# Attention scores, shifted scores and positions in two tiles of 64 rows, in a two-layer decoder on 8 cores

### What does this kernel compute?

```python
# attention 0 (x with itself)
scores = einsum('bhtd,bhsd->bhts', q, k) / sqrt(8)
attn = einsum('bhts,bhsd->bhtd', softmax(scores), v)
# attention 1 (y with ctx, relative positions, mask)
scores1 = einsum('bhqd,bhkd->bhqk', q + r_w_bias, k)
rel = (pos_enc[0] @ Wk + bk).reshape(256, 16, 8).transpose(1, 0, 2)
scores2 = rel_shift(einsum('bhqd,hkd->bhqk', q + r_r_bias, rel))
scores = where(mask == 1, -1e9, (scores1 + scores2) / sqrt(128))
out = einsum('bhqk,bhkd->bhqd', softmax(scores), v) @ Wo + bo
# rel_shift: pad one column on the left, read the rows as (k + 1, q), drop the first, read as (q, k)
# attention 2 (y with ctx, additive bias) has the form of attention 0
```

### What was edited?

The key stacks hold two copies instead of four: copy e keeps heads e and 2 + e of the group (`mask` by block number modulo 2). A matmul takes 64 rows of the query stack and of a copy, rows 64p to 64p + 63, at `tile_position=(64 * p, 0)`, and so reads head 2p + e alone. `scores` and `positions` go through the two tiles in turn. `shifted` becomes one call for each pair of heads p, four matmuls in one tile. The statements of TensorE, ScalarE, VectorE and GpSimd are put in another order, and most `keep_warm` calls are replaced by `fill` calls in other places; the order of stores and loads on the DMA queue stays.

```diff
-        k_stack = [sb(f"k_stack{i}", [128, HG, G, T], F16) for i in range(4)]
+        k_stack = [sb(f"k_stack{i}", [128, 2, G, T], F16) for i in range(4)]
...
             def key_stack(i, b):
                 pool.wait_ge(S[f"k{i}_all"], b + 1)
-                for j in range(HG):
+                for j in range(2):
                     pool.tensor_scalar(k_stack[i][:, j, 2 * b:2 * b + 2, :], k_all[:, i % 2, 2 * b:2 * b + 2, :],
                                        head_mask[:, j:j + 1], head_ones[:, j:j + 1], ALU.mult, ALU.add
                                        ).then_inc(S[f"k{i}_stack{b}"], 1)
...
# TensorE, scores
-                for p in range(2):
-                    if n == CROSS0 and s:
-                        pe.wait_ge(S["summed"], (s - 1) * HG + 2 * p + 2)
-                    for j in (2 * p, 2 * p + 1):
-                        last = pe.matmul(ps[:, 2 * (s % turns) + p, (j % 2) * T:(j % 2) * T + T],
-                                         q_stack[:, n, u, g, :], k_stack[i][:, j, g, :], start=True, stop=True)
-                    last.then_inc(S["scores"], 1)
+                if n == CROSS0 and s:
+                    pe.wait_ge(S["summed"], s * HG)
+                for e in range(2):
+                    for p in range(2):
+                        rows = slice(64 * p, 64 * p + 64)
+                        last = pe.matmul(ps[:, 2 * (s % turns) + p, e * T:e * T + T], q_stack[rows, n, u, g, :],
+                                         k_stack[i][rows, e, g, :], start=True, stop=True, tile_position=(64 * p, 0))
+                        if e:
+                            last.then_inc(S["scores"], 1)
...
-            def shifted(n, s, pairs=(0, 1)):
+            def shifted(n, s, p):
+                rows = slice(64 * p, 64 * p + 64)
...
-                    for j in (2 * p, 2 * p + 1):
-                        for c in range(QT):
-                            last = pe.matmul(shifted_place(p, j, c),
-                                             k_stack[KEYS_OF[n]][:, j, g, HALF * c:HALF * c + HALF],
-                                             q_max[:, s, :], start=n != CROSS0,
+                for e in range(2):
+                    for c in range(QT):
+                        last = pe.matmul(shifted_place(p, 2 * p + e, c),
+                                         k_stack[KEYS_OF[n]][rows, e, g, HALF * c:HALF * c + HALF],
+                                         q_max[rows, s, :], start=n != CROSS0,
...
-            def positions(u, g, p):
+            def positions(u, g, pairs=(0, 1)):
...
-                for j in (2 * p, 2 * p + 1):
-                    last = pe.matmul(ps[:, bank + p, (j % 2) * T:(j % 2) * T + T], q_stack[:, 3, u, g, :],
-                                     k_stack[K_REL][:, j, g, :], start=True, stop=True)
-                last.then_inc(S["x2"], 1)
+                for e in range(2):
+                    for p in pairs:
+                        rows = slice(64 * p, 64 * p + 64)
+                        last = pe.matmul(ps[:, bank + p, e * T:e * T + T], q_stack[rows, 3, u, g, :],
+                                         k_stack[K_REL][rows, e, g, :], start=True, stop=True, tile_position=(64 * p, 0))
+                        if e:
+                            last.then_inc(S["x2"], 1)
...
# TensorE's order, between the two layers
-            keep_warm(13, TAIL)
             turn_x(1)
             f0_gate(1)
             f0_up(1)
-            select_y()
             turn_h(0)
+            pe.wait_ge(S["ho"], (QT + 1) * (CROSS0 + 1))
+            fill(2)
             f0_down(0)
+            project_y()
+            turn_h(1)
             pe.wait_ge(S["v_ready"], 3)
-            fill(1)
-            keep_warm(4, TAIL)
+            fill(2)
...
-            keep_warm(13)
+            select_y()
+            pe.wait_ge(S["v_ready"], 3)
+            fill(4)
             pe.wait_ge(S['ema_out'], 1)
             pe.transpose(ps[:, 2, 0:HALF], ema_out[:, HALF * 0:HALF * 0 + HALF], ident).then_inc(S['ema_back'], 1)
-            keep_warm(9)
...
# GpSimd's order, first half
             key_stack(K_SELF, 1)
+            key_stack(K_REL, 0)
             key_stack(K_REL, 1)
-            key_stack(K_REL, 0)
...
-            key_stack(K_CROSS0, 0)
...
             root(0, 0)
-            weights_grid(0)
-            key_stack(K_CROSS0, 1)
...
+            key_stack(K_CROSS0, 0)
+            key_stack(K_CROSS0, 1)
+            weights_grid(0)
...
# VectorE's order, self attention
             maxima(SELF, 4)
-            weights_scales(0)
-            weights_steps(0)
             maxima(SELF, 5)
...
             queries_lo(0)
+            take_positions(0)
+            weights_steps(0)
+            take_positions(1)
             weights_scales(1)
-            take_positions(0)
-            take_positions(1)
...
# constants
-    mask = (p[:, None] // BLOCK == np.arange(HG)[None]).astype(np.float32)
+    mask = (p[:, None] // BLOCK % 2 == np.arange(2)[None]).astype(np.float32)
```

More of the change, by code:

```diff
@@ L265, in _ @@
         def _(sp):
[L266 to L274, removed]
             def store(u, g):
@@ L295, in load @@
                              ).then_inc(S[f"rel_in{u}{g}"], 16)
[L298 to L303, removed]
+            for t, src, loaded in (
+                    (in_a[:, :], a["in_a"], "ld_a"),
+                    (c16[:, :, :], a["c16"], "ld_c16"), (columns[:, :], a["columns"], "ld_columns"),
+                    (in_x[:, :], a["in_x"], "ld_x"),
+                    (mask_all[:, :], a["mask_BxS2_ik0"].to_broadcast((128, T)), "ld_mask"), (x_tok[:, :, :], a["x"].rearrange("t p f -> p t f"), "ld_xtok"),
+                    (w_ffn[:, :], a["w_ffn"], "ld_f0"), (rows[:, :], a["rows"], "ld_rows"),
+                    (bo_all[:, :], a["L0_xattn_bo"].to_broadcast((128, D)), "ld_bo"),
+                    (in_y[:, :], a["in_y"], "ld_y"), (w12[:, :, :], a["w12"], "ld_f1")):
+                sp.dma_start(t, src).then_inc(S[loaded], 16)
+            store(0, 0)
+            store(0, 1)
+            load(0, 0)
+            store(0, 2)
+            load(0, 1)
+            store(0, 3)
+            load(0, 2)
+            store(1, 0)
+            load(0, 3)
+            store(1, 1)
+            load(1, 0)
+            store(1, 2)
+            load(1, 1)
+            store(1, 3)
+            load(1, 2)
+            load(1, 3)
             sp.wait_ge(S["y"], norm(5, QT - 1) + 1)
@@ L697, in _ @@
             select_max(SELF, 0)
-            scores(SELF, 3)
-            select_max(SELF, 1)
+            select_keys(K_CROSS0, 0, TAIL, masked)
             pe.wait_ge(S["mask_ready"], 1)
@@ L702, in _ @@
             pe.wait_ge(S["k2_lo"], 1)
-            shifted(SELF, 0)
-            select_keys(K_CROSS0, 0, TAIL, masked)
-            scores(SELF, 4)
+            shifted(SELF, 0, 0)
+            select_max(SELF, 1)
+            scores(SELF, 3)
+            shifted(SELF, 0, 1)
             select_max(SELF, 2)
-            shifted(SELF, 1)
+            shifted(SELF, 1, 0)
+            shifted(SELF, 1, 1)
             pe.wait_ge(S["k2_all"], 1)
@@ L710, in _ @@
             select_max(SELF, 3)
-            shifted(SELF, 2)
+            shifted(SELF, 2, 0)
+            scores(SELF, 4)
+            shifted(SELF, 2, 1)
             weighted(SELF, 1)
-            shifted(SELF, 3)
+            shifted(SELF, 3, 0)
             scores(SELF, 5)
+            shifted(SELF, 3, 1)
             weighted(SELF, 2)
+            scores(SELF, 6)
             weighted(SELF, 3)
-            scores(SELF, 6)
             select_max(SELF, 4)
             turn_out(SELF, 0, TAIL)
-            pe.wait_ge(S["q_max"], slot(SELF, 4) + 1)
+            select_max(SELF, 5)
+            shifted(SELF, 4, 0)
+            shifted(SELF, 4, 1)
+            pe.wait_ge(S["q_max"], slot(SELF, 5) + 1)
             fill(1)
-            select_max(SELF, 5)
-            shifted(SELF, 4)
+            select_max(SELF, 6)
             scores(SELF, 7)
-            shifted(SELF, 5)
-            select_max(SELF, 6)
             select_keys(K_CROSS0, 1, 0, masked)
-            pe.wait_ge(S["q_max"], 7)
+            shifted(SELF, 5, 0)
+            shifted(SELF, 5, 1)
+            pe.wait_ge(S["q_max"], slot(SELF, 6) + 1)
+            fill(2)
             turn_y0(0)
-            pe.wait_ge(S["att"], 1)
-            weighted(SELF, 4)
+            shifted(SELF, 6, 0)
             project_query(0)
             select_queries(3, 0, 2)
+            pe.wait_ge(S["yT"], 0 + 1)
+            fill(1)
             select_max(SELF, 7)
@@ L736, in _ @@
             pe.wait_ge(S["q1_lo"], 1)
-            pe.wait_ge(S["k1_stack0"], HG)
-            pe.wait_ge(S["k1_stack1"], HG)
-            positions(0, 0, 0)
-            positions(0, 0, 1)
-            shifted(SELF, 6)
+            pe.wait_ge(S["k1_stack0"], 2)
+            pe.wait_ge(S["k1_stack1"], 2)
+            positions(0, 0)
+            positions(0, 1)
+            shifted(SELF, 6, 1)
+            pe.wait_ge(S["att"], 1)
```

(79 more changed lines are left out.)

362 lines of the change are left out of this document (195 added, 167 removed).

### Where does the old version spend its time?

The page is one execution under the profiler, slowest core; times in us unless marked ns, Lnnn a source line. Parts: engine busy times, 40 slices in busy tenths (PEclk is TensorE's granted clock), DMA queues, the critical chain, the costliest instruction groups (busy, mean ns, idle before and its releaser), DMA issues.

```text
span 157.3 us, 3341 instructions; the slowest of 8 cores (152.7 to 157.3 us)
## 1 busy us (share of the span) xinstructions
PE 125.6 (80%) x1214; PEld 82.2 (52%) x1214; DVE 107.0 (68%) x317; ACT 79.3 (50%) x172; POOL 59.5 (38%) x93
## 2 busy tenths in 40 slices
PE   7879998797898757877487799888978999877740
PEld 2557774664656545656356463543436778533320
DVE  3299997757655854378497288936858974688861
ACT  3165967279465964574315412211224889259330
POOL 7047969940700083000300014481162793154201
PEclk9999999659999995999999999779999999999997
DMA  4885000006699896998530000000000000000001
GB/s 130 155 196 210 6 0 6 2 39 179 71 262 246 175 176 203 235 116 214 111 127 4 0 0 0 4 0 0 0 2 0 4 0 4 2 0 4 0 0 33
DMA packets 4162, 11.48 MB, mean 73 GB/s; under 512 B 433, under 2 KB 1458, under 8 KB 4146
## 3 DMA queue, kind: packets, MB, share of 16 engines
q1 hardware_dynamic: 4146, 11.26, 30.6%
HBM read 6.92 MB, written 4.34 MB: 72 GB/s over the span
## 4 chain that ended last, share of the span: by engine, by line
PE 35%; DMA 24%; DVE 14%; ACT 10%; POOL 9%; issue 6%; POOLq 1%; DVEq 0%; SPq 0%; ACTq 0%
DMA scores_x<-padded 15%; DMA rel<-scores_x 9%; PE ps L579 6%; POOL k_stack L316 6%; PE ps L536 4%; PE ps L520 4%; PE ps L479 3%; DVE y L1333 2%; PE ps L647 2%; DVE max_parts L1302 1%; PE ps L544 1%; POOL rstd L337 1%; ACT k_all L971 1%; ACT padded L1093 1%; ACT probs L1000 1%
## 5 line engine op out<-in xcount | busy, mean ns | idle before, releaser
L1000 ACT ACTIVATE probs<-ps 128x512 f32<-128x512 f32 x48 | 26.1, 596 | 6.8 <-PE ps L520 6.6
L579 PE MATMUL ps<-k_all 128*128 128x512 f16 x96 | 25.4, 411 | 1.2 <-DVE k_all L1579 1.2
L337 POOL TENSOR_TENSOR rstd<-var_eps,mhalf 128x1 f32<-128x1 f32 (+1 forms) x11 | 6.3, 572 | 51.9 <-DVE var_eps L1317 44.6
L316 POOL TENSOR_SCALAR k_stack<-k_all,columns 128x512 f16<-128x512 f16 x28 | 22.2, 804 | 9.4 <-ACT k_all L971 9.3
L1293 DVE CUSTOM_DVE_ANT_0 rel_sum<-rel,ps 128x256 f32<-128x256 f32 x32 | 18.0, 621 | 10.3 <-DMA rel<-scores_x 8.0
L1302 DVE TENSOR_REDUCE max_parts<-ps 128x4 f16<-128x1024 f32 x16 | 18.9, 1221 | 0.7 <-PE ps L479 0.6
L520 PE MATMUL ps<-q_max,k_stack 128*128 128x128 f16 x192 | 16.3, 227 | 2.4 <-ACT q_max L990 2.2
L479 PE MATMUL ps<-k_stack,q_stack 128*128 128x256 f16 x96 | 15.1, 275 | 2.5 <-DVE neg_max L1293 1.3
L1025 ACT ACTIVATE padded<-ps 128x512 f32<-128x512 f32 x13 | 14.0, 1133 | 4.7 <-PE ps L568 4.7
L579 PEld LDWEIGHTS ps<-k_all 128*128 128x128 f16 x96 | 10.2, 108 | 11.7 <-issue 3.3
L536 PE MATMUL ps<-probs,v_aug 128*32 128x128 f32 x384 | 14.9, 284 | 0.5 <-ACT probs L1000 0.5
(11 more groups left out here) (281 smaller groups left out, 243.6 us busy)
## 6 DMA issues: line engine op xcount, KB each, us to landing
scores_x<-padded SPq DMA_DIRECT2D x8, 514.0 KB, 8.1
rel<-scores_x SPq DMA_DIRECT2D x8, 512.0 KB, 6.8
w_ffn<-dram_w_ffn SPq DMA_DIRECT2D x1, 560.0 KB, 9.5
in_x<-dram_in_x SPq DMA_DIRECT2D x1, 512.0 KB, 6.8
w<-dram_w SPq DMA_DIRECT2D x1, 512.0 KB, 9.6
in_a<-dram_in_a SPq DMA_DIRECT2D x1, 320.0 KB, 3.4
in_y<-dram_in_y SPq DMA_DIRECT2D x1, 256.0 KB, 10.3
mask_all<-dram_mask_BxS_ik SPq DMA_DIRECT2D x1, 128.0 KB, 6.7
```

The costliest lines, as they stand in the source:

```text
L316: pool.tensor_scalar(k_stack[i][:, j, 2 * b:2 * b + 2, :], k_all[:, i % 2, 2 * b:2 * b + 2, :], head_mask[:, j:j + 1], head_ones[:, j:j + ...
L337: pool.tensor_tensor(rstd[:, k, u:u + n], var_eps[:, k, u:u + n], mhalf[:, 0:n], ALU.pow).then_inc(S["rstd"], n)
L579: pe.matmul(ps[:, bank, :], k_all[:, 0, 0, 0:128], k_all[:, 0, 0:2, :].rearrange("p g t -> p (g t)"), start=True, stop=True)
L1000: act.activation(probs[:, u, h:h + 2, :, :].rearrange("p h c t -> p (h c t)"), ps[:, SHIFT_BANK + p, :], ACT.Exp).then_inc(S["exp"], 1)
```

### How fast was the old version?

| | before |
|---|---|
| time, median of 2 runs | 164.26 us (163.61 to 164.91) |
| the profiled execution's own time | 159.1 us |
| its span, slowest core (cores 152.7 to 157.3) | 157.3 us |
| TensorE matmul busy / weight load busy | 125.6 / 82.2 us |
| VectorE / ScalarE / GpSimd busy | 107.0 / 79.3 / 59.5 us |
| mean granted clock, dies 0 and 1 | 0.962 / 0.966 |
| chain that ended last | PE 35%, DMA 24%, DVE 14%, ACT 10%, POOL 9%, issue 6% |

### What was predicted before the run?

TensorE was taken as nearly full in the self-attention and last attention, with DMA bounding the stores and loads between. Terms: 164.3 - 2.5 (front) - 1 (last attention) - 1 (fillers) - 0.3 (order) = 159.5 us, range 154.5 to 164.0.

### What happened to the run time?

The edit cost 6.5% of the run time.

| | before | after |
|---|---|---|
| time, median of all executions | 163.18 us (158.63 to 164.91, 10 runs) | 169.37 us (167.58 to 171.28, 11 runs) |
| ratio of undisturbed executions, 95% interval | | 1.065 (1.056 to 1.074) |
| the profiled execution's own time | 159.1 us | 170.5 us |
| span, slowest core (all cores) | 157.3 us (152.7 to 157.3) | 168.7 us (163.2 to 168.7) |
| mean granted clock, by core | 0.950 to 0.981 | 0.808 to 0.873 |

The ratio compares only executions in which no die ran behind the other; for the kernel before these lie near 159 us, so it is well above the 3.8% between the medians of all executions. The kernel became slower by about 6% in that comparison; 159.5 us had been forecast.

What follows compares the result with a forecast made beforehand.

Steps and rivals of the forecast that it cites:

- The sum: Whole kernel: 164.3 us less 2.5, 1, 1 and 0.3 us of savings gives 159.5 us.
- The rival: Self-attention and last attention: idler TensorE loses clock, 4.5 us in the last, as much in self-attention; about 168 us; slower, 0.12.
- The front: Before the first store: halved GpSimd copies on the chain and VectorE's maxima there, taken as 2.5 us gained.
- All DMA then starts that much earlier; its length stays: Stores and loads of shifted positions: they start earlier by the 2.5 us gained before the first store, at unchanged length.
- The last attention, 1 us gained by the shorter matmuls: Last attention: 1 us of the matmul saving taken, as ScalarE and VectorE then bound.
- Thirteen keep-warm matmuls taken out between the halves of the feed-forward layer, 1 us gained: Feed-forward layer: fillers of 2.81 us on the chain go; 1 us taken, as the second half's input may not be ready.
- Shifted scores, of which little was expected: Shifted scores: matmuls keep their count and stay in one half of the array each, so little gain expected.

### Why was the prediction wrong?

**What was forecast and what came.** 159.5 us (154.5 to 164.0) was forecast, a gain of 3%. The kernel took 169.4 us in the median, 3.8% more than the 163.2 us of all executions before, and 6.5% more (interval 5.6 to 7.4%) by the ratio that stands with the times.

**The main cause.** TensorE lost its clock: the 64-row matmuls and the removed fillers hold it up less. The mean granted clock went from 0.95 to 0.98 by core down to 0.81 to 0.87. In the cross attention it fell from 0.93 to 1.00 by core to 0.71 to 0.81, and that stage went from 45.6 to 48.9 us up to 52.3 to 57.1; on the slowest cores from 47.9 to 57.1 us, 9.2 of the 11.4 us by which the spans differ.

Both parts of the change lower the clock. The tiles do: with nothing but the filler matmuls cut to 64 rows, the kernel before went from 160.6 to 172.5 us, and the clock between the attentions from 0.95 to 0.68 at no less busy time, so the height of a matmul counts for the clock. With the tiles in the old order the clock from 50 to 90 us fell from 0.91 to 1.00 by core to 0.70 to 0.96, and the cross attention took 48.4 to 53.9 us, though the whole kernel lost only some 2 us by medians whose ranges overlap (165.0 against 163.0 us); with each matmul of scores and positions issued twice, the clock came back to 0.87 to 1.00 and the stage to 47.3 to 51.2 us. The new order does too: with it and 128-row matmuls the clock from 40 to 50 us was 0.66 to 0.72, before 1.00; in the kernel after it was 0.50 to 0.76, and nine of the removed fillers brought it back to 0.88 to 1.00. That the clock carries the stage's loss, and not the order in some other way, shows in one kernel, that with the tiles, most of the new order and 22 fillers: its cross attention took 48.2 us on the core at a clock of 1.00 and 53.6 us on those at 0.81, with transfers of the same median length (6.5 against 6.3 and 6.5 us).

The new order costs apart from that behind the cross attention. With 128-row matmuls the feed-forward stage, the moving average and the last attention lost 7 us on the slowest core, with a clock of 0.70 to 0.71 in the feed-forward stage on all cores, where seven of the eight had 1.00 before; with the tiles in the old order these stages lost nothing but 1.6 us in the feed-forward layer on five cores, where one had it before. A few pieces of the order put back, with the 22 fillers, took the ratio from 1.065 to 1.023. The Trainium skill, "TensorE: Matmul & The Clock Gate", section "What's actually happening", says that the slow clock is the default and that activity releases it; these traces agree in that the clock fell from 1.00 to between 0.50 and 0.76 at 40 to 50 us, where fillers had been taken out.

**The step that failed.** The sum took every saving at an unchanged clock, and gave the loss of the clock, by shorter matmuls and fewer fillers, a chance of 0.12 as a rival. The rival came, at 169 us where it had said 168; but that near number is luck, as its place was wrong. It was looked for in the self attention and the last attention, whose TensorE is fullest, with a quarter of each at half clock, and both kept 1.00 while their slots ran. It was the cross attention that fell, where TensorE waits for transfers and other engines, and the stages behind it (0.76 from 90 to 125 us on the slowest core, before 0.95). And the prediction had only half of the mechanism: it named shorter work and fewer fillers, not that each half-height matmul counts for less.

**The front, 2.5 us by halved copies ahead of the first store: right in kind, somewhat smaller.** The first store came 1.7 us sooner (32.5 against 34.2 us). The self attention's second norm came 2.8 us sooner on the slowest cores, but 1.6 us by the medians of the eight (40.4 against 42.0 us). GpSimd's copies took 10.8 instead of 22.2 us.

**"All DMA then starts that much earlier; its length stays", of the stores and loads of shifted positions: missed.** The first store came sooner, but the store of the second query half's second group came at 61.6 us instead of 55.2, because its positions were copied behind a slot's exponentials, and the last load was issued at about 81.6 us instead of 77.2. The prediction had read that the order of the queue was unchanged, and not what each transfer waits for in the lists of the other engines. It is a small part of the stage's loss, as far as the runs tell. With the store moved forward, to 58.7 us, the cross attention took 53.5 us, but the clock was also higher. With the new order and 128-row matmuls the store came as late on cores 4 to 7, 8.5 to 9.9 us behind the one ahead of it, and the stage took 47.8 to 49.1 us.

**The last attention, 1 us gained by the shorter matmuls: missed.** Four scores took 0.39 instead of 0.60 us, a third less where half had been hoped for. The slots (one half of the queries and four heads each) did go faster, 1.47 us apart instead of 1.54 on average, now at ScalarE's pace, but a table load of 1.28 us stood ahead of the first exponential, brought by a warm-up of Silu that the new order puts between two tanh. With that statement and GpSimd's split of the side input, which stood between two steps of the fp4 values, put back, this stage and the feed-forward stage shrank by 1.4 and 0.9 us, and the kernel took 166.5 us (ratio 1.024, interval 1.008 to 1.040).

**Thirteen keep-warm matmuls taken out between the halves of the feed-forward layer, 1 us gained: missed.** They were on the chain by 2.81 us, but the second half's input wasn't ready any sooner without them: it was turned 4.15 us after GpSimd's root instruction for the cross attention's second norm, before 4.16 us. TensorE waited 3.97 us for VectorE instead, and ran the next matmuls at half clock.

**Shifted scores, of which little was expected: missed in the kernel's favour.** A pair's four matmuls share one tile, but the two pairs' calls overlap where they stand next to each other: eight took 0.41 us instead of 0.61.

**What stays open.** The length of the transfers differs between cores and adds to the cross attention: in the kernel after a core at a clock of 0.78 took 55.3 us with a median transfer of 8.1 us, another at 0.78 took 53.4 us with 6.1 us. What sets that length wasn't looked into, though with 128 rows in the new order the four cores with 7.7 to 8.1 us took 51.0 to 54.4 us and the four with 5.7 to 6.7 us took 47.8 to 49.1, at clocks of 0.84 to 0.94 and 0.90 to 0.93. The wait for all four sums instead of two isn't the cause (169.7 us with the pairwise wait, ratio 1.051). How the new order's loss behind the cross attention divides between its waits and its lower clock wasn't taken apart beyond the table load and the split. Whether the tiles gain anything in time when the clock is held wasn't reached: with scores and positions issued twice, in the old order, the clock was 0.93 to 0.99 and the time 162.2 us, 1.8% over the kernel before (0.4 to 3.3%).

### What carries over to other kernels?

Before making TensorE's work shorter or its matmuls lower, read the granted clock stage by stage and ask what will hold it afterwards: here fillers of half the height alone cost 11.8 us, and tiles that took four scores from 0.60 to 0.39 us gained nothing in the whole kernel, as the stage that waits most lost its clock. Look at all cores, too: the slowest core's 54.4 us with 128 rows in the new order stood beside long transfers on one die, and the other die's cores took 47.8 to 49.1 us. When a change also comes with a new order, look for the statements that moved across a table switch, between the steps of a chain, or behind the copy that a store waits for; and test tile and order apart, since neither alone gave the time of both. Fillers on the chain of waits may be covering another engine's time: a filler isn't a cost when what follows it waits for another engine.

### What did the runs show of the hardware that was not expected?

- A matmul on 64 rows holds up the granted clock less than one on 128: with only the fillers cut to 64 rows it went from 0.95 to 0.68 over 35 us, at 32.63 us busy instead of 30.64.
- Two calls of four matmuls each, one in the upper and one in the lower 64 rows and issued one whole call after the other, overlapped: eight in 0.41 us, four alone in 0.38.
- The same kernel's cores differ by their clock: with the tiles in the old order the span was 153.3 us at 0.974 and 161.4 us at 0.902.
